# Second norm partly inside the attention loop, logits from centred values, one zero-padded spread product

### What is the reference?

```python
x = x + tanh(g_xattn[0]) * attn0(layernorm(x), ctx, bias, w_out)   # 16 heads of 8, 32 batches, 56 x 1500
x = x + tanh(g_ffn[0])   * moe0(layernorm(x))                      # 8 experts of 64, top 2, gelu
x = x + tanh(g_xattn[1]) * attn1(layernorm(x), ctx)                # one head of 128
x = x + tanh(g_ffn[1])   * moe1(layernorm(x))                      # 8 experts of 512, top 2, relu

layernorm(x) = (x - mean(x)) / sqrt(var(x) + 1e-5)
moe(h): logits = h @ router_w + router_b
        weights = softmax over the two largest logits, 0 for the other experts
        sum over e of weights[e] * (act(h @ W1[e] + b1[e]) @ W2[e] + b2[e])
```

### Which lines change?

The centring, squares and variances of blocks 0 to 2 of the second norm stand in the loop's batches 30 and 31. The routing logits are computed from the centred values and multiplied by the inverse deviation afterwards. The two float16 parts of the weights lie in one zeroed tile, at partitions 0 and 32, so that one product with doubled selectors spreads their sum; the output biases are split in the same way. Constants of the mixtures are loaded inside the last batch. In the fourth norm the logits take the place of the spreads between the variances.

```diff
-ROUTE_STEPS = 18
+ROUTE_STEPS = 19
+        w16_pad = sc_flat[:, 2 * S2 + T:2 * S2 + T + T // 2]
+        w16 = w16_pad.bitcast(F16)
+        w16_rows = [w16[LOW * h:LOW * h + E, :] for h in range(2)]       # LOW = 32
+        for at in (0, LOW):
+            late += [(sel0_sb[at:at + E, :, :].rearrange("e i (t p) -> e (i t) p", t=2), sel1[:, :, 0:F0]),
+                     (sel1_sb[at:at + E, :, :], sel1),
+                     (b2_sb[at:at + E, 0, :], b2_0), (b2_sb[at:at + E, 1, :], b2_1)]
-        NORM_IN = [..., (updated, (B,) * NQ), ...]
+        NORM_IN = [..., (updated, (B - 3,) * (NQ - 1) + (B,)), ...]
+        def last_norm_tensor(pe):
+            for c in range(NQ):
+                centre(pe, 3, c)
+            for c in range(NQ):
+                variance(pe, 3, c)
+                route_tensor(pe, 1, c)
+            for c in range(NQ - 1):
+                spread_scale(pe, 3, c)
         def weights_vector(dve, layer, c):
-            dve.tensor_copy(wT[:, chunk(c)], turned_weights(layer, c)[0:E, 0:TQ]).then_inc(wT_done, 1)
-            dve.tensor_copy(w16[0][:, chunk(c)], wT[:, chunk(c)]).then_inc(w_high, 1)
-            dve.tensor_tensor(w16[1][:, chunk(c)], wT[:, chunk(c)], w16[0][:, chunk(c)], ALU.subtract)
+            dve.tensor_copy(w16_rows[0][:, chunk(c)], turned_weights(layer, c)[0:E, 0:TQ]).then_inc(w_high, 1)
+            dve.tensor_tensor(w16_rows[1][:, chunk(c)], turned_weights(layer, c)[0:E, 0:TQ], w16_rows[0][:, chunk(c)], ALU.subtract)
         def route_vector(dve, layer, between):
+            dve.wait_ge(ln_inv, NQ * (2 * layer + 2))
+            link(dve.tensor_tensor(rt[0], logits_bank(layer), per_token(std[0:RT, 1, :]), ALU.mult))
-        FIRST = 10
-        EXP_AT = 5
+        FIRST = 12
+        EXP_AT = 8
             def spread(k):                                               # mixture0
-                for half in range(2):
-                    last = pe.matmul(unit_bank(k), sel0_sb[:, i, :], w16[half][:, chunk(c)], ...)
+                pe.matmul(unit_bank(k), sel0_sb[:, i, :], w16[:, chunk(c)], start=True, stop=True)
             def output(k):
-                    pe.matmul(y0_bank(c), b2_sb[:, 0, :], wT[:, chunk(c)], start=True, stop=False)
+                    for half in range(2):
+                        pe.matmul(y0_bank(c), b2_halves[:, half, 0, :], w16[:, chunk(c)], start=half == 0, stop=False)
+            spread_scale(pe, 1, 0)
+            centre(pe, 1, NQ - 1)
+            spread_scale(pe, 1, 1)
+            spread_scale(pe, 1, 2)
+            variance(pe, 1, NQ - 1)
+            route_tensor(pe, 0, NQ - 1)
             pe.wait_ge(late_in, LATES)
             for k in range(FIRST):
                 hidden(k)
+                if k == 2:
+                    spread_scale(pe, 1, NQ - 1)
-            for c in range(NQ):
-                weights_tensor(pe, 0, c)
+            weights_tensor(pe, 0, 0)
+            weights_tensor(pe, 0, 1)
...
+                if k in (2, 4):
+                    pe.wait_ge(w_low, k // 2)
+                    weights_tensor(pe, 0, k // 2 + 1)
         def mixture0_vector(dve):
-            for c in range(NQ):
-                weights_vector(dve, 0, c)
+            weights_vector(dve, 0, 0)
             for k in range(UNITS0):
                 weigh(k)
+                if k in (0, 2, 4):
+                    weights_vector(dve, 0, k // 2 + 1)
         def second_attention_sync(sp):
-            sp.wait_ge(attended, B)
+            sp.wait_ge(pad_zero, 2)
             for dst, src in late:
                 sp.dma_start(dst, src).then_inc(late_in, 16)
...
             def spread(k):                                               # mixture1
-                for half in range(2):
-                    last = pe.matmul(ps_t[:, 1, 0:TQ], sel1_sb[:, e, :], w16[half][:, chunk(c)], ...)
+                pe.matmul(ps_t[:, 1, 0:TQ], sel1_sb[:, e, :], w16[:, chunk(c)], start=True, stop=True)
             def base(c):
-                pe.matmul(ps_t[:, 2, 0:TQ], b2_sb[:, 1, :], wT[:, chunk(c)], start=True, stop=True)
+                for half in range(2):
+                    last = pe.matmul(ps_t[:, 2, 0:TQ], b2_halves[:, half, 1, :], w16[:, chunk(c)], ...)
+                if k == 0:
+                    spread_scale(pe, 3, NQ - 1)
         # GpSimd, in the last batch and behind it
+                    if b == B - 1 and t == 1:
+                        pool.memset(sel_pad, 0.0).then_inc(pad_zero, 1)
+                        pool.memset(b2_sb, 0.0).then_inc(pad_zero, 1)
+            pool.memset(w16_pad, 0.0).then_inc(w16_zero, 1)
+            pool.tensor_copy(b2_halves[:, 0, :, :], b2_sb).then_inc(b2_split, 1)
+            pool.tensor_tensor(b2_halves[:, 1, :, :], b2_sb, b2_halves[:, 0, :, :], ALU.subtract).then_inc(b2_split, 1)
         # ScalarE and VectorE, in batch B - 2
+                    if b == B - 2 and t in (4, 5, 6):
+                        square(act, 1, t - 4)
+                        if b == B - 2 and t in (4, 5, 6) and j == 1:
+                            copy_centred(dve, 1, t - 4)
         # TensorE, in the last two batches and behind them
+                    if b == B - 2 and t in (3, 4, 5):
+                        centre(pe, 1, t - 3)
+                    if b == B - 1 and t == 6:
+                        for c in range(NQ - 1):
+                            variance(pe, 1, c)
             attend(B - 1, 0, range(PIECES[6][0][2], KC))
+            attend(B - 1, 1, range(0, KC))
+            route_tensor(pe, 0, 0)
+            pe.wait_ge(ln_std, NQ + NQ - 1)
             project(B - 2)
-            attend(B - 1, 1, range(0, KC))
             spread_sums(B - 1)
+            route_tensor(pe, 0, 1)
+            route_tensor(pe, 0, 2)
             project(B - 1)
-            norm_tensor(pe, 1)
             mixture0_tensor(pe)
```

More of the change, by code:

```diff
@@ L53 @@
 E = 8
+LOW = 32
 F0, F1 = 64, 512
@@ L148, in flamingo @@
         rm = sb("rm", [RT, 4, TR])
-        wT = sc_flat[0:E, 0:T]
-        sq = [ptT[:, 0:T]] + [sc_flat[:, 2 * S2:2 * S2 + T]] * 3
+        late_sq = sc_flat[:, 2 * S2:2 * S2 + T]
+        cent1 = kv[:, 1, 0:(NQ - 1) * TQ]
+        scaled1 = hl[:, :, :].rearrange("p a n -> p (a n)").bitcast(F32)
         mix = ptT[:, 0:E // 2 * NQ * TQ].rearrange("p (k n) -> p k n", n=TQ)
-        w16 = [sc_flat[0:E, at:at + T // 2].bitcast(F16) for at in (T, 2 * S2 + T)]
+        w16_pad = sc_flat[:, 2 * S2 + T:2 * S2 + T + T // 2]
+        w16 = w16_pad.bitcast(F16)
+        w16_rows = [w16[LOW * h:LOW * h + E, :] for h in range(2)]
         x_out = ptT[0:RT, 0:TR * D].rearrange("p (i d) -> p i d", d=D)
+        scaled3 = ptT[:, TR * D:TR * D + T]
         k2T = ptT[:, 0:4 * S2].bitcast(F16).rearrange("p (r u h n) -> p r u h n", r=2, u=2, h=2)
@@ L243, in flamingo @@
         wT_raw = sem("wT_raw")
-        wT_done = sem("wT_done")
+        pad_zero = sem("pad_zero")
+        w16_zero = sem("w16_zero")
+        b2_split = sem("b2_split")
         hidden0 = sem("hidden0")
@@ L354, in centred @@
         def centred(r, c):
+            if r == 1:
+                return (ps_m[:, :] if c < NQ - 1 else ps_t[:, 2, :])[:, 0:TQ]
             if r == 2:
@@ L357, in centred, with squares, centred_out, scaled @@
             return (ps_s[:, c, :] if c < TH else ps_t[:, 0, :])[:, 0:TQ]
+        def squares(r, c):
+            if r == 0:
+                return ptT[:, chunk(c)]
+            return kv[:, 0, chunk(c)] if r == 1 and c < NQ - 1 else late_sq[:, chunk(c)]
+        def centred_out(r, c):
+            return cent1[:, chunk(c)] if r == 1 and c < NQ - 1 else normed[:, chunk(c)]
+        def scaled(r, c):
+            if r == 1:
+                return scaled1[:, chunk(c)]
+            return scaled3[:, chunk(c)] if r == 3 else normed[:, chunk(c)]
         def scale_bank(r, c):
+            if r == 1:
+                return (ps_t[:, 0, :], ps_t[:, 1, :], ps_o[:, :], ps_m[:, :])[c]
             if r == 2:
                 return ps_t[:, 2, :] if c < NQ - 1 else ps_m[:, :]
+            if r == 3:
+                return (ps_t[:, 2, :], ps_m[:, :], ps_t[:, 1, :], ps_o[:, :])[c]
             return (ps_t[:, 1, :], ps_t[:, 2, :], ps_o[:, :], ps_m[:, :])[c]
-        def variances(r, c):
-            return scale_bank(r, c)[0:RT, BANK - TC:BANK]
+        def variances(r, c, n=1):
+            if r % 2 == 0:
+                return scale_bank(r, c)[0:RT, BANK - TC:BANK]
+            bank = ps_m[:, :] if r == 1 else ps_t[:, 1, :]
+            return bank[0:RT, BANK - TR + TC * c:BANK - TR + TC * (c + n)]
         def centre(pe, r, c):
@@ L369, in centre @@
             pe.wait_ge(sem_in, n_in[c])
-            if r == 2 and c > 0:
+            if r == 2 and c == 0:
+                pe.wait_ge(w_low, NQ)
+            if (r == 2 and c > 0) or (r == 1 and 0 < c < NQ - 1):
                 pe.wait_ge(ln_out, NQ * r + c)
@@ L377, in variance @@
                 pe.wait_ge(ln_done, NQ * r + c)
+            if r == 1 and c == 0:
+                pe.wait_ge(ln_out, NQ * r + NQ - 1)
```

(140 more changed lines are left out.)

39 lines of the change are left out of this document (23 added, 16 removed).

### What does the profiler show before the change?

How to read it: one execution, slowest core, us unless ns; L and a number is a source line. 1 busy time by engine, 2 the same in 40 slices (tenths; PEclk the granted TensorE clock), 3 DMA queues, 4 the chain that set the end, 5 groups by cost and what they waited for, 6 DMA issues and landing times.

```text
span 1227.4 us, 34103 instructions
## 1 busy us (share of the span) xinstructions
PE 1162.0 (95%) x13540; PEld 924.6 (75%) x13540; DVE 805.8 (66%) x2198; ACT 801.8 (65%) x1443; POOL 635.0 (52%) x630
## 2 busy tenths in 40 slices
PE   5379999999999999999999999989899999999998
PEld 4269999999999999999999988734688888344443
DVE  2157777777777777777777775352676772687776
ACT  3157777777777777777777765231566562899997
POOL 1178878888888888888888874082011100000000
PEclk8579999999999999999999999676999997899999
DMA  6663444344444434444444420940088740000000
GB/s 157 176 187 97 103 113 115 95 115 102 115 107 108 121 93 112 101 116 113 98 120 97 112 54 3 262 93 0 7 174 174 153 101 1 1 1 9 8 1 16
DMA packets 150407, 114.49 MB, mean 93 GB/s; under 512 B 30548, under 2 KB 131336, under 8 KB 150248
## 3 DMA queue, kind: packets, MB, share of 16 engines
q1 hardware_dynamic: 149864, 111.30, 37.7%
q10 hardware_dynamic: 384, 1.00, 0.3%
HBM read 62.75 MB, written 3.07 MB: 54 GB/s over the span
## 4 chain that ended last, share of the span: by engine, by line
PE 91%; DVE 2%; DMA 2%; ACT 1%; POOL 1%; SPq 1%; issue 1%; DVEq 0%
PE ps_t L1437 24%; PE ps_o L1452 13%; PE ps_s L1427 12%; PE ps_s L879 5%; PE ps_o L851 4%; PE ps_t L653 4%; PE ps_m L1402 3%; PE ps_o L889 3%; PE ps_m L889 3%; PE ps_s L814 3%; PE ps_t L837 2%; PE ps_m L1468 2%; PE ps_t L879 1%; PE ps_s L372 1%; PE ps_o L1461 1%; PE ps_t L900 1%
## 5 line engine op out<-in xcount | busy, mean ns | idle before, releaser
L1315 DVE CUSTOM_DVE_ANT_0 sc<-ps_s,bias_sb 128x500 f32<-128x500 f32 x672 | 442.0, 675 | 197.6 <-PE ps_s L1427 193.5
L1239 ACT ACTIVATE ptT<-ps_t 125x512 f32<-125x512 f32 x672 | 382.4, 614 | 188.2 <-PE ps_t L1437 180.0
L1437 PEld LDWEIGHTS ps_t<-id_sb,sc 128*125 128x125 f32 x2688 | 401.3, 188 | 22.9 <-issue 0.2
L1437 PE MATMUL ps_t<-id_sb,sc 128*125 128x128 f32 x2688 | 405.1, 273 | 0.0
L1153 POOL TENSOR_SCALAR sc<-sc,negmax 128x1500 f32<-128x1500 f32 x224 | 340.2, 1519 | 110.8 <-DVE negmax L1323 110.6
L1427 PE MATMUL ps_s<-kst,qbd 120*128 120x500 f16 (+2 forms) x672 | 257.4, 384 | 23.3 <-POOL qbd L1138 23.2
L1452 PE MATMUL ps_o<-ptT,vp 125*32 125x112 f32 x6144 | 173.7, 261 | 0.0
L1452 PEld LDWEIGHTS ps_o<-ptT,vp 125*32 125x32 f32 x6144 | 143.0, 110 | 15.4 <-issue 0.2
L1138 POOL TENSOR_TENSOR qbd<-qs,window_sb 120x280 f16<-120x280 f16 (+2 forms) x160 | 85.5, 560 | 41.0 <-DMA qs<-q_rows 41.0
L989 DVE TENSOR_TENSOR kst<-kst 128x448 f16<-128x448 f32 x128 | 77.9, 622 | 41.2 <-ACT kst L967 40.8
L1427 PEld LDWEIGHTS ps_s<-kst,qbd 120*128 120x128 f16 (+2 forms) x672 | 67.4, 100 | 43.2 <-POOL qbd L1138 23.7
(11 more groups left out here) (214 smaller groups left out, 1600.3 us busy)
## 6 DMA issues: line engine op xcount, KB each, us to landing
kv<-in_ctx_dram SPq DMA_DIRECT2D x24, 672.0 KB
kst<-kT SPq DMA_DIRECT2D x96, 118.1 KB
kst<-hl SPq DMA_DIRECT2D x96, 118.1 KB
kvx<-in_ctx_dram SPq DMA_DIRECT2D x12, 672.0 KB
kst<-in_ctx_dram SPq DMA_DIRECT2D x12, 672.0 KB
kst<-kT SPq DMA_DIRECT2D x96, 70.9 KB
kst<-hl SPq DMA_DIRECT2D x96, 70.9 KB
normed<-in_ctx_dram SPq DMA_DIRECT2D x8, 672.0 KB
```

Of the source, the lines that this page charges most:

```text
L1239: act.activation(turned(t, q), ps_t[0:KP, q, :].rearrange("p (c r) -> p c r", r=P), ACT.Exp).then_inc(probs, 1)
L1315: dve.tensor_tensor_reduce(out=sc[:, s, KT * j:KT * (j + 1)], in0=ps_s[:, j, 0:KT], in1=bias_sb[:, t, KT * j:KT * (j + 1)], scale=SCALE0, ...
L1437: last = pe.transpose(ps_t[0:KP, q, P * c:P * (c + 1)], sc[:, slot(n), KP * cc:KP * (cc + 1)], id_sb[:, :])
```

### How long did it take before?

| what | before |
|---|---|
| time, median of 3 runs | 1225.06 us (1222.12 to 1225.94) |
| profiled execution: time, span | 1229.2 us, 1227.4 us |
| mean granted TensorE clock | 0.938 |
| busy: TensorE, VectorE, ScalarE, GpSimd | 95%, 66%, 65%, 52% |
| chain that ended last: TensorE, VectorE, ScalarE | 91%, 2%, 1% |
| HBM traffic over the span | 54 GB/s |

### What happened to the run time?

Run time went down by 4.3%.

| what | before | after |
|---|---|---|
| time, median | 1224.89 us (1222.12 to 1225.94, 4 runs) | 1171.67 us (1169.22 to 1172.77, 4 runs) |
| profiled execution: time, span | 1229.2 us, 1227.4 us | 1171.04 us, 1169.2 us |
| mean granted TensorE clock | 0.938 | 0.966 |
| busy: TensorE, VectorE, ScalarE, GpSimd | 95%, 66%, 65%, 52% | 95%, 68%, 68%, 54% |

The ratio is 0.9566 (95% interval 0.9544 to 0.9588): 53.2 us less, where 28 were forecast and 1180 us was the lower bound. The two profiled spans lie 58.2 us apart, since the profiled execution of before (1229.2 us) was longer than the four timed ones; differences by stage are taken from these two traces.

A forecast was written before the change was run, and what follows sets the result against it. TensorE was taken to set the end where the change acts, almost all at the low clock. Terms of -8.5, -12 and -8 summed to about -28 us: 1197 us, between 1180 and 1211.

The forecast's parts named there:

- the three stretches: Up to the first output product, from 814 us on, and the last stage: -8.5, -12 and -8 us.
- First output product 8 to 9 us earlier, net of the loop: Second norm to first mixture's first output product: 12 to 13 us earlier, 8 to 9 after the loop's cost.
- the price of the products that stay between the loop and the first hidden product: Ahead of the first hidden product: about 11 us of products remain, so it starts near 780, loop's cost not counted.
- The order of the splits: Before the first mixture's first spread: one of four weight splits stands there instead of all; no size of its own.
- The loop's cost, about 4 us: In the loop: three centrings of 0.75 us and 24 one-column products cost about 4 us at full clock.
- About 12 us from 814 us on: 8 of work, and 4 for the chance that the clock holds: First mixture: 16 spread products fewer and halved bias products give about 8; shorter waits holding the clock, up to 15, put at 4.
- About 8 us in the last stage, 5 to 6 of them from the spreads: Last stage: one of two spread products goes, 5 to 6 of 13.4 us; base products 1.5, last norm about 1.
- The last norm's reordering: Last norm: its logits and later spread together give about 1 us.
- The way to a slower time, stalls in the last two batches from zeroed tiles and earlier loads: Loop's last two batches: added products and waits stall them, low clock lasts longer, ending near 1232 us; slower given 0.04.

### Why was the prediction wrong?

The direction was right and the size was half of it: 28 us were forecast, 53.2 were measured. Each of the three stretches gave about twice its term, for reasons that the sum priced too low or put at nothing.

The main cause of the outcome is the new form of the spread of the routing weights: one product over 128 zero-padded partitions in place of two over 8. It acts in two ways. It costs less by itself: with each spread done as two products over 8 partitions again, the kernel took 1186.05 us instead of 1171.67, 14.4 us more. And with it TensorE's clock comes back after a wait: with a wait of about 3 us added in the first mixture the kernel took 1176.93 us, the clock falling to 0.5 and returning within 4 us; with two products over 8 partitions and the same wait it took 1201.92 us, and in the profiled execution, the longest of four, the clock stayed at 0.5 for 30 us. With such a wait in place the new form is worth 25.0 us. How much of the clock's part is the padding, and how much that two products became one, is not shown.

- *First output product 8 to 9 us earlier, net of the loop.* It came 16.8 us earlier, 1.9 of them ahead of the changed code (the last output projection before the inserted products starts at 720.30 us before and 718.42 after). The step that failed is the price of the products that stay between the loop and the first hidden product. The sum put 11 us on them, and at the low clock they come to about that: by the rows of the kernel before, one centring, three spreads of the inverse deviation, the variances of a block and a quarter of the logits are 1.67 + 3 x 1.89 + 1.31 + 1.45, 10 us. They ran at 1.0 and took 5.0 us (774.96 to 779.93). From the last attention product to the first hidden product it took 27.6 us before and takes 8.8. With the norm's three blocks and their logits put back behind the loop the kernel took 1183.63 us, 12.0 more, and the clock was at 0.5 from about 768 to 792 us again; but up to 6.2 us of that are waits of the put-back kernel's own. So this gain is the clock's and the waits', not only that of products moved. From the first hidden to the first output product, where the sum had nothing, it took 21.9 us and takes 17.8. The order of the splits, which the prediction counted on, is not the reason: with all four blocks split first the kernel took 1172.84 us. Their four blocks then took 5.1 us, against 9.9 in the kernel before, with two operations of 0.6 us for each split instead of three of up to 1.5.
- *The loop's cost, about 4 us.* From the same output projection to the last attention product it took 44.8 us before and takes 52.7: 7.9 more. Two things were not in the sum. The 24 one-column products were followed by the dip of the clock, in which the 24 transposes took 4.39 us instead of 3.00. And TensorE waited 2.8 us in the last batch but one, where it waited 0.8 before: VectorE's copies of the centred blocks, which wait for ScalarE's squares, hold up the running maxima behind them.
- *About 12 us from 814 us on: 8 of work, and 4 for the chance that the clock holds.* The stretch from the first output product to the second attention's scores became 24.4 us shorter, and the clock held at 1.0 throughout. The prediction named this outcome, up to 15 us more, and gave it a quarter of its weight; that term was mis-sized. It looked only at the length of the waits. TensorE was busy for 33.46 of the 34 us at 0.51, so no wait within them could explain why the clock stayed low. That the spreads in their old form go with it is what the two runs with the added wait show, 30 us at 0.5 against less than 4.
- *About 8 us in the last stage, 5 to 6 of them from the spreads.* It gave 17.3. The step that failed took half of the two spread products' 13.4 us as all that goes. Putting the old form back lengthened the stage by 10.6 us. An expert's period went from 5.13 to 4.73 us: 0.19 for the product saved, and 0.21 because the other one no longer contracts over 8 partitions between products over 128. With one product over 8 partitions the period was 4.94 us and the kernel took 1177.35 us. Half of the 0.21 stood on the row of the next product, the first of the following expert (0.68 us against the 0.57 of the others), and was not counted. The last norm's reordering, put at about 1 us together with its later spread, gave 4.8 (22.0 to 17.2 us).
- *The way to a slower time, stalls in the last two batches from zeroed tiles and earlier loads.* There was a stall, the 2 us more of waits in the last batch but one, but from VectorE's copies. From 740 to 787 us TensorE was busy without a break, so neither the zeroing nor the loads made it wait.

For the price of the few partitions, the Trainium skill has a rule, "TensorEngine Tiling (Array Packing)", under Key Properties: changing the tiling mode drains TensorE. The 0.21 us per spread are in line with it; that products over 8 partitions run in another mode is shown by no run here. On the clock, "TensorE: Matmul & The Clock Gate", under What's actually happening, says that the low clock is the default and that recent activity releases it. Here TensorE counted as busy for 5.00 of 5 us at 0.5, so the busy time of a profile does not tell the activity that releases it.

What is not isolated: put back one at a time, the norm's place accounts for 12.0 us, or about 6 without the waits of that run's own, and the old form of the spreads with the wait for 30.3, or 27.4 when each time is set against the kernel before in its own series of runs, of the 53.2. The last norm's reordering went from 22.0 to 17.2 us by the traces, and the eight halved bias products save about 3 us (0.75 to 0.38 each); neither was undone on its own. Some 3 to 12 us are left unassigned, and the kernel with both the wait and the old form varied by 12 us between runs.

### What carries over to other kernels?

Read a stretch's granted clock before its busy time: a TensorE that is busy for the whole of a stretch at 0.5 has half of it to give back, and the question is what it does there that keeps the clock down. A product that contracts over a few partitions among products over 128 cost more here than its columns, part of it on the next product's row; zero-padded to 128 it was cheaper on TensorE, and two such products became one. When a change removes both a wait and what follows it, price the clock as its own term, at both levels, and not as a small addition.

### What did the runs show of the hardware that was not expected?

- A wait of TensorE of about 3 us was followed by about 4 us at 0.5 where each spread was one product over 128 partitions, and by 30 us where it was two products over 8, with TensorE shown as busy throughout both.
- A spread of 448 float16 columns took 0.19 us over 128 partitions and 0.29 over 8, and the product behind it 0.57 and 0.67.
- In the loop, with no wait at all, 24 one-column products (2.45 us) were followed by a clock of 0.5 for some 4 us: the 24 transposes behind them took 4.39 us instead of 3.00, in every run that has these products there.
